# Attention head outputs: added by GpSimd from two ScalarE copies instead of by VectorE from PSUM

### What does this kernel compute?

```
q, k, v = (xs @ W.T + b for W, b in ((Wq, bq), (Wk, bk), (Wv, bv)))     # split in 8 heads of 64
energy = einsum('nhqd,nhkd->nhqk', q, k)
attn = softmax(energy / sqrt(64), axis=3)
out = einsum('nhql,nhld->nhqd', attn, v)
out = out.reshape(N, -1, C)                                             # [heads, queries, 64] read as [1024, 512]
x = x + (out @ Wo.T + bo).reshape(N, C, H, W)
```

### What does the change do?

Before, ScalarE copied the lower half of pO, with the bias, to OB in one instruction, and VectorE added the upper half, read from PSUM, in two instructions of 64 partitions, one for even and one for odd queries. Now, for chunks 0 to 14, ScalarE copies both halves to OB, each by two instructions that put even queries on partitions 0 to 63 and odd ones on 64 to 127. The lower half is copied in the step in which the chunk's product is finished, the upper half in the step after it, behind that step's exponential. GpSimd adds the two over 128 partitions in one instruction, another step later. Chunk 13 has all four copies in one step (59) and its sum in the next. Chunk 14, which GpSimd added before too (in two dependent instructions, from a copy that ScalarE made of the upper half), has its four copies in step 63. Chunk 15 stays with VectorE. The next product waits for the upper copy (a_otop) in place of the sum (a_o).

```diff
@@ memory
-                (72 * KB, "OB0", [D, 512], F32), (74 * KB, "OB1", [D, 512], F32),
+                (72 * KB, "OB0", [P, 2, CT, D], F32), (74 * KB, "OB1", [P, 2, CT, D], F32), (74 * KB, "OB_last", [D, 512], F32),
-                (64 * KB, "OTOP", [D, 512], F32),
+WHOLE_AT_ONCE = 13
@@ gpsimd_program
+    def head_output(ck):
+
+        h, parity = chunk_of(ck)
+        pool.wait_ge(S["a_otop"], ck + 1)
+        OB = M["OB"][ck % 2]
+        pool.tensor_tensor(OT[:, :, parity, h * D:(h + 1) * D], OB[:, 1], OB[:, 0], ALU.add).then_inc(S["a_o"], 1)
...
                 pool.tensor_tensor(HL[:, 1, :], QK[:, :], f32(HL[:, 0, :]), ALU.subtract).then_inc(S["a_proj_lo"], 1)
+            if g >= 2 and finished(g - 2) not in (None, WHOLE_AT_ONCE):
+                head_output(finished(g - 2))
+            if finished(g - 1) == WHOLE_AT_ONCE:
+                head_output(WHOLE_AT_ONCE)
...
         elif kind == "X":
 
-            pool.wait_ge(S["a_otop"], 1)
-            pool.wait_ge(S["a_obot"], g + 1)
-            h, parity = chunk_of(g)
-            rows = slice(h * D, (h + 1) * D)
-            top, bottom = (b[:, :].rearrange("d (a j two) -> d two j a", j=CT, two=2) for b in (M["OTOP"], M["OB"][g % 2]))
-            pool.wait_ge(S["a_norm"], STEPS)
-            pool.tensor_tensor(OT[0:D, :, parity, rows], top[:, 0], bottom[:, 0], ALU.add).then_inc(S["a_half"], 1)
-            pool.wait_ge(S["a_half"], 1)
-            pool.tensor_tensor(OT[D:P, :, parity, rows], top[:, 1], bottom[:, 1], ALU.add).then_inc(S["a_o"], 1)
+            head_output(g)
@@ tensor_program, values
             elif ck < NCH * HEADS - 1:
-                pe.wait_ge(S["a_o"], ck)
+                pe.wait_ge(S["a_otop"], ck)
@@ scalar_program
-    def bottom(ck):
+    def output_half(ck, bottom):
 
         h, _ = chunk_of(ck)
         act.wait_ge(S["a_pv"], ck + 1)
         if ck >= 2:
             act.wait_ge(S["a_o"], ck - 1)
-        act.activation(OB[ck % 2][:, :], output_bank(B, ck)[D:P, :], ACT.Identity, bias=b_v[D:P, h:h + 1])\
-           .then_inc(S["a_obot"], 1)
+        bank = output_bank(B, ck)[D:P, :] if bottom else output_bank(B, ck)[0:D, :]
+        bank = bank.rearrange("d (a j two) -> d two j a", j=CT, two=2)
+        for k in range(2):
+            there = OB[ck % 2][k * D:(k + 1) * D, 0 if bottom else 1]
+            if bottom:
+                last = act.activation(there, bank[:, k], ACT.Identity, bias=b_v[D:P, h:h + 1])
+            else:
+                last = act.activation(there, bank[:, k], ACT.Copy)
+        last.then_inc(S["a_obot" if bottom else "a_otop"], 1)
 
     def attend(g):
         if g + 1 < STEPS:
             exp(g + 1)
         if finished(g) is not None and g not in COPIES_FIRST and g < STEPS - 1:
-            bottom(finished(g))
+            output_half(finished(g), True)
+        if g >= 1 and finished(g - 1) not in (None, WHOLE_AT_ONCE):
+            output_half(finished(g - 1), False)
+        if finished(g) == WHOLE_AT_ONCE:
+            output_half(WHOLE_AT_ONCE, False)
@@ scalar_program, kind "X"
-            bottom(n)
             if n == 2 * HEADS - 2:
-                act.wait_ge(S["a_tr"], 2 * (STEPS - 1))
-                act.activation(M["OTOP"][:, :], pO[0:D, :], ACT.Copy).then_inc(S["a_otop"], 1)
+                output_half(n, True)
+                output_half(n, False)
+            else:
+                act.wait_ge(S["a_pv"], n + 1)
+                act.wait_ge(S["a_o"], n - 1)
+                act.activation(M["OB_last"][:, :], output_bank(B, n)[D:P, :], ACT.Identity,
+                               bias=b_v[D:P, HEADS - 1:HEADS]).then_inc(S["a_obot"], 1)
@@ vector_program, attend and lows: no head outputs any more (chunk 15's is called from the list)
-        if finished(g) is not None and g not in COPIES_FIRST and g < STEPS - 1:
-            head_output(finished(g))
...
-        if g in COPIES_FIRST:
-            head_output(finished(g))
```

More of the change, by code:

```diff
@@ L53 @@
     "a_proj", "a_proj_out", "a_proj_hi", "a_proj_lo", "a_qk",
-    "b_bias", "b_ohi", "b_olo", "b_olo_pool", "a_otop", "a_half", "b_y", "b_res", "b_tok", "b_copy", "b_stat", "b_aggr", "b_var", "b_root",
+    "b_bias", "b_ohi", "b_olo", "b_olo_pool", "a_otop", "b_y", "b_res", "b_tok", "b_copy", "b_stat", "b_aggr", "b_var", "b_root",
     "b_vec", "b_sel", "b_scale",
@@ L1064, in head_output @@
         top = output_bank(B, ck)[0:D, :].rearrange("d (a j two) -> d two j a", j=CT, two=2)
-        bottom = OB[ck % 2][:, :].rearrange("d (a j two) -> d two j a", j=CT, two=2)
+        bottom = M["OB_last"][:, :].rearrange("d (a j two) -> d two j a", j=CT, two=2)
         rows = slice(h * D, (h + 1) * D)
```

### Where does the old version spend its time?

How to read it: one execution, slowest core, us unless ns; L and a number is a source line. 1 busy time by engine, 2 the same in 40 slices (tenths; PEclk the granted TensorE clock), 3 DMA queues, 4 the chain that set the end, 5 groups by cost and what they waited for, 6 DMA issues and landing times.

```text
span 334.1 us, 4914 instructions; the slowest of 8 cores (331.1 to 334.1 us)
## 1 busy us (share of the span) xinstructions
PE 319.3 (96%) x1695; PEld 258.8 (77%) x1695; DVE 256.3 (77%) x508; ACT 221.2 (66%) x407; POOL 132.8 (40%) x129
## 2 busy tenths in 40 slices
PE   6899999999999999999999999989999999999993
PEld 5687888787878788888888888868788877757582
DVE  1688658978787778878878788898979798879552
ACT  1466436868677786876878768896666575456632
POOL 0323116243743552654554534574654343331200
PEclk9899999999999999999999999999999999999998
DMA  6920043003303224411410434358000000000006
GB/s 158 325 88 31 0 96 95 0 2 94 94 33 94 44 62 119 96 31 35 113 42 1 96 94 126 96 125 224 1 0 2 0 2 0 0 3 0 32 31 190
DMA packets 12313, 22.37 MB, mean 67 GB/s; under 512 B 1280, under 2 KB 3456, under 8 KB 12160
## 3 DMA queue, kind: packets, MB, share of 16 engines
q1 hardware_dynamic: 12288, 22.05, 25.1%
HBM read 9.46 MB, written 2.10 MB: 35 GB/s over the span
## 4 chain that ended last, share of the span: by engine, by line
PE 80%; DVE 10%; ACT 5%; DMA 2%; issue 2%; SPq 0%; ACTq 0%
PE pT L587 14%; PE pJ L559 9%; PE pO L603 8%; PE pO L604 8%; PE pS L577 8%; PE pS L576 8%; PE pJ L637 6%; PE pv L779 4%; PE pq L559 2%; DVE PL L1084 2%; DMA consts<-in_consts 2%; PE pv L730 1%; DVE OT L1068 1%; DVE OT L1067 1%; ACT OB L880 1%
## 5 line engine op out<-in xcount | busy, mean ns | idle before, releaser
L457 POOL TENSOR_SCALAR PR<-PR,rinv 128x1024 f32<-128x1024 f32 x64 | 72.0, 1125 | 113.5 <-DVE rinv L1058 113.5
L1084 DVE TENSOR_TENSOR PL<-pT,PH 128x512 fp32r<-128x512 f32 x128 | 82.2, 684 | 24.0 <-ACT PH L902 23.3
L902 ACT ACTIVATE PH<-pT 128x512 fp32r<-128x512 f32 x128 | 69.6, 596 | 42.2 <-PE pT L587 41.9
L1054 DVE TENSOR_REDUCE nmax<-pS 128x1 f32<-128x1024 f32 x64 | 78.0, 1218 | 11.8 <-PE pS L577 11.4
L871 ACT ACTIVATE PR<-pS,nmax 128x1024 f32<-128x1024 f32 x64 | 71.5, 1118 | 1.6 <-DVE nmax L1054 1.2
L587 PE MATMUL pT<-consts,PR 128*128 128x128 f32 x512 | 67.3, 274 | 2.7 <-DVE PL L1084 2.4
L587 PEld LDWEIGHTS pT<-consts,PR 128*128 128x128 f32 x512 | 58.8, 141 | 13.7 <-issue 4.8
L576 PE MATMUL pS<-KHL,QS 128*128 128x512 f32 x128 | 50.5, 395 | 0.2 <-ACT PR L871 0.2
L577 PE MATMUL pS<-KHL,QS 128*128 128x512 f32 x128 | 50.3, 393 | 0.0
L603 PE MATMUL pO<-PH,VS 128*128 128x512 f32 x120 | 48.7, 406 | 0.5 <-DVE OT L1068 0.5
L604 PE MATMUL pO<-PL,VS 128*128 128x512 f32 x120 | 47.3, 394 | 0.0
(11 more groups left out here) (208 smaller groups left out, 450.1 us busy)
## 6 DMA issues: line engine op xcount, KB each, us to landing
KHL<-HL SPq DMA_DIRECT2D x22, 256.0 KB, 3.6
QS<-HL SPq DMA_DIRECT2D x22, 128.0 KB, 3.0
X<-in_x_tokens SPq DMA_DIRECT2D x4, 512.0 KB, 9.6
raw_q<-in_wqk SPq DMA_DIRECT2D x8, 256.0 KB, 3.6
raw_wv<-in_wv SPq DMA_DIRECT2D x2, 512.0 KB, 8.2
KHL<-KHL SPq DMA_DIRECT2D x2, 512.0 KB, 4.3
raw_image<-in_wo SPq DMA_DIRECT2D x1, 1024.0 KB, 6.5
X<-in_x SPq DMA_DIRECT2D x2, 512.0 KB, 7.6
```

What stands on the lines that cost most here:

```text
L457: pool.tensor_scalar(PR[g % 2][:, :], PR[g % 2][:, :], M["rinv"][:, g:g + 1], 1.0, ALU.mult, ALU.mult)\
L902: act.activation(PH[ck % 2][:, 4 * half:4 * half + 4, (g % 4) * P:(g % 4 + 1) * P], pT[half][:, :].rearrange("p (k n) -> p k n", k=4), ACT ...
L1054: dve.tensor_reduce(nmax[:, g:g + 1], pS[g % 2][:, :], AX.X, ALU.max, negate=True).then_inc(S["a_max"], 1)
L1084: dve.tensor_tensor(PL[ck % 2][:, ks, qs], pT[half][:, :].rearrange("p (k n) -> p k n", k=4), f32(PH[ck % 2][:, ks, qs]), ALU.subtract).th ...
```

### How long did it take before?

| | before |
|---|---|
| median of 3 runs | 339.06 us |
| the profiled execution's own time | 335.88 us |
| its span on the slowest core | 334.1 us |
| spans of the 8 cores | 331.1 to 334.1 us |
| TensorE matmul busy | 319.3 us, 96% |
| VectorE busy | 256.3 us, 77% |
| ScalarE busy | 221.2 us, 66% |
| GpSimd busy | 132.8 us, 40% |
| chain of work that ended last | TensorE 80%, VectorE 10%, ScalarE 5% |

### What did the forecast say?

TensorE was taken to bound the attention stage. Losses of 1.15 us (step 48), 0.6 us (steps 59 and 63) and 0.8 us (GpSimd), less 1.0 us won, gave about +1.5 us: 340.5 us, range 337.0 to 342.5.

### What happened to the run time?

New time over old: 1.0146, so slower.

The changed kernel takes 344.14 us (median of 7 runs) where the kernel before takes 338.19 us (7 runs). The ratio is 1.0146, 95% interval 1.0115 to 1.0178: slower by 1.5%, or 4.9 us. Two of the seven runs of the changed kernel (379.45 and 351.96 us), in which cores of one die show a lower clock than the other cores, are left out of the ratio.

A forecast was written before the change was run, and what follows sets the result against it.

The forecast's parts named there:

- The sum of the prediction, +1.5 us: Whole kernel: 1.15 + 0.6 + 0.8 - 1.0, about +1.5 us; slower was given chance 0.45.
- VectorE off the path: Attention stage, 60 to 265 us: VectorE's removed adds are mostly off the path; about 1 us won at low parts.
- The gain is handed back in the same steps: Upper pairs in steps 8, 12, 16: no loss counted; 0.7 us more on ScalarE, free where it waits.
- Step 48: ScalarE has no slack there; the upper pair ahead starts TensorE's next values near 223.0 us: 1.15 us lost.
- The clock: Behind step 48's wait: no term for a clock fall; only the 1.15 us delay was counted.
- Step 59, with both pairs in one step, Step 63, the other one with both pairs: Both pairs together delay PH by about 0.3 us in this step.
- Steps 51 and 55: Lower pair, in the step where it is copied: 0.75 us against 0.68 us for one copy, so no loss.
- GpSimd: Steps 9 and 17: about 0.9 us more per chunk may delay a normalisation by 0.4 us, 0.8 us in all.

### Why the prediction had the right side and too small a size

The prediction said slower (chance 0.45), 340.5 us against 339.06 us, with a range of 337.0 to 342.5 us; the kernel took 344.14 us, 1.5% more than before (interval 1.2% to 1.8%). The main cause is ScalarE's copy of the upper half of pO in step 48. It stands ahead of TensorE's next values, in a step in which ScalarE is behind already, and made TensorE wait 2.07 us instead of 0.54 us. On five of eight cores the granted clock then fell from 1.00 to 0.5 for a while, which doubled the price. With this chunk alone put back to VectorE the loss fell from 1.46% to 0.70% (2.6 us back); with this chunk alone changed (and the last one that the change touches, which costs 0.05 us) the kernel was 0.55% slower.

The sum of the prediction, +1.5 us, failed in two steps above all: it left out the clock behind the wait (1.5 us on five cores), and it put the copies of the upper half at nothing in steps 8, 12 and 16, where they cost 1.9 us. It also mis-sized the copies in steps 48 and 59, and 0.8 us of the +1.5 us stood for a delay by GpSimd that cost nothing; without this term the forecast would have been 0.7 us. Below, a pair is the two copies of 64x256 that ScalarE makes of one half of pO, lower or upper, and a step starts with its first transposition.

**VectorE off the path: right.** The prediction took the work that left VectorE to be mostly off the path, with about 1 us to win where its adds held up the low parts. The steps 8, 12 and 16 did start 0.40 us earlier each, 1.2 us in all; of each 0.40 us, 0.22 to 0.24 us was a wait for the low part that is gone.

**The gain is handed back in the same steps: missed.** The prediction counted no loss for the upper pairs in steps 8, 12 and 16. There ScalarE's list also has a projection to copy, and it has no pause in which the copies could go. Step 8 on core 5 of the changed kernel:

```profile
80.58 1.10 PE L589 MATMUL pT<-consts,PR 128*128 128x128 f32 x8
...
81.25 0.75 ACT L889 ACTIVATE OB<-pO 64x256 f32<-64x256 f32 x2
...
82.15 0.47 PE L605 MATMUL pO<-PH,VS 128*128 128x512 f32 x1 [0.47 <-ACT OB L889]
```

The transpositions came 0.4 us earlier, and then TensorE waited 0.47 us for the upper pair. The next steps started 0.62 to 0.67 us later, so each such chunk lost 0.24 us net, 0.7 us for the three.

**Step 48: the right mechanism, the size too small.** The prediction gave step 48 a loss of 1.15 us, because the upper pair delays TensorE's next values; it cost 1.52 us on every core by the wait alone. The lower pair was mis-sized: 0.95 us, not the 0.75 us estimated from a copy of 128x256 out of another tile in 0.40 us, where the one copy of 64x512 before had taken 0.68 us. With the bias a copy of 64x256 takes 0.47 us, without it 0.375 us. So the exponential started 0.26 us later, and the upper pair with its start took 1.26 us more up to the first product. The Trainium skill's page "Perfetto Trace Analysis", section "Optimizing Scalar/DVE Operations", says that each instruction of ScalarE carries an overhead of its own, and that grouping into larger ones can help where the engine is saturated; this trace agrees, with 0.95 us for two halves against 0.68 us for the whole. The halves also read every eighth element where the whole reads them in order, and no run separates the two.

**The clock: missed.** The prediction priced the wait in step 48 by its length only. On cores 0, 2 and 5 that was enough (1.52 us); on cores 1, 3, 4, 6 and 7 matmuls that followed each other every 0.23 us did so every 0.43 us behind the wait, and the step cost 2.99 to 3.10 us. With this chunk put back the wait was 0.5 us again, and no core lost its clock in that stretch. The records show 1.00 and 0.5 only, 2.4 and 1.2 GHz. The Trainium skill's page "TensorE: Matmul & The Clock Gate", section "What's actually happening", has these same two states and none between; the trace agrees.

**Step 59, with both pairs in one step: the size too small.** The prediction let the two pairs of step 59 delay PH by 0.3 us; step 60 started 0.80 us later on all cores. Core 5 of the changed kernel:

```profile
271.60 0.95 ACT L887 ACTIVATE OB<-pO,consts 64x256 f32<-64x256 f32 x2 [1.43 <-PE pO L606]
272.58 0.77 ACT L889 ACTIVATE OB<-pO 64x256 f32<-64x256 f32 x2
273.37 0.60 ACT L1021 ACTIVATE raw_image<-pJ 128x512 f32<-128x512 f32 x1
273.86 1.08 ACT L915 ACTIVATE PH<-pT 128x512 fp32r<-128x512 f32 x2
...
275.32 1.16 PE L589 MATMUL pT<-consts,PR 128*128 128x128 f32 x8 [1.52 <-DVE PL L1099]
```

The four copies took 1.75 us where one of 0.69 us was, so PH came 1.06 us later; VectorE, freed of its adds, won back 0.26 us of that. TensorE waited 1.52 us for the low part, against 0.72 us before:

```profile
271.59 1.16 PE L587 MATMUL pT<-consts,PR 128*128 128x128 f32 x8 [0.72 <-DVE PL L1084]
```

**Steps 51 and 55: missed, 0.25 us each.** The prediction held that the longer lower pair costs nothing in the step in which it is copied. In steps 51 and 55 it stands ahead of the copy that frees the output projection's bank; 0.95 us instead of 0.68 us makes TensorE wait for it, 0.7 us in two waits against 0.2 us in one.

**Step 63, the other one with both pairs: forecast 0.3 us, measured 0.05 us.** PH came 0.57 us later there, but VectorE's next small instruction, which hangs on ScalarE's root behind PH, took 0.15 us instead of 0.68 us, and with it the delay was nearly gone.

**GpSimd: wrong.** 0.8 us was forecast, because its addition would delay the normalisation in steps 9 and 17. In the trace the normalisation did start 0.9 us later in step 9 and 0.4 us later in step 17, but there was room for it: steps 10 and 18 started 0.04 us later at most. With a second instruction of 0.40 us behind each addition step 10 started 0.35 us later, and the kernel took 1.72% more than before, within the noise of the changed kernel's 1.46%. The addition itself took 0.75 us, less than the 0.9 us taken for it.

The terms, as measured: -1.2 (steps 8, 12, 16) + 1.9 (behind them) + 1.5 (step 48) + 0.5 (steps 51 and 55) + 0.8 (step 59) + 0.05 = 3.6 us by waits, and 1.5 us more where the clock fell: 5.1 us, against 4.9 us by the ratio (3.9 to 6.0 us by its interval). That the two agree so well is in part luck: the time is the slowest core's, and before step 1 and behind step 63 the cores differ by -1.1 to +2.9 us between the two executions. With the chunks of the steps 8, 12, 16, 48 and 59 put back to VectorE, and the ten others left as changed, the kernel was 0.21% slower than before, and its interval (-0.07% to +0.48%) holds no change.

What the change is worth elsewhere was also seen: from step 20 to 47 seven chunks run the new way and no step is longer or shorter by more than 0.04 us on five of the eight cores; on the others a late transfer, which came before the change too, moved step 40. In such steps ScalarE waited before its copies to PH, as this line of the kernel before shows (its start, duration and, in brackets, the idle time before it):

```profile
140.30 1.09 ACT L902 ACTIVATE PH<-pT 128x512 fp32r<-128x512 f32 x2 [1.05 <-PE pT L587]
```

A pair of 0.75 us fits into that 1.05 us, but little is left of it. This is the same step of the changed kernel, on core 2:

```profile
139.88 1.09 ACT L915 ACTIVATE PH<-pT 128x512 fp32r<-128x512 f32 x2 [0.17 <-PE pT L589]
```

In the run with five chunks put back to VectorE this chunk still ran the new way; there a transfer held ScalarE up by 0.25 us two steps earlier, and the next step started 0.23 us late on core 2. TensorE was busy in all of the 20 us from 140 to 160 us of the kernel before and had no pause that a freed VectorE could have shortened, so 1.3 us less on VectorE for each chunk brought nothing either.

### What carries over to other kernels?

Moving work from one helper engine to another is priced step by step, not by the engines' mean load: ScalarE was busy 66% of the time here and still had no slack for five of the fifteen chunks, and these five made nearly all of the loss. Where an engine executes a list in order, look at what stands directly behind the new instruction, and whether the bottleneck waits for it; a buffer that the bottleneck is about to overwrite should be emptied by the engine that has slack in that very step, which may be another one in each stage. With five chunks on VectorE and ten on ScalarE and GpSimd the loss was gone within the noise; whether another place in ScalarE's list would have saved it too was not tried. The wait that grew by 1.5 us cost 3.0 us where the clock fell behind it, so a long single wait deserves more care than its length suggests.

### What did the runs show of the hardware?

- The same wait of 2.1 us, at the same place of three kernels, was followed by a half-speed clock on 5 of 8 cores of the changed kernel, on 5 of 8 with only the chunk of that step (and the last one) changed, and on 4 of 8 with a second GpSimd instruction for each chunk; with waits of 0.5 to 0.6 us there, in the kernel before and in two that had this chunk put back, it fell on none of 24. Behind the wait of 1.52 us ahead of step 60 it fell on none of the 24 cores that had it. So a part of the cost of such a wait changes from core to core and from run to run, and the slowest core decides.
- Halving a ScalarE copy from PSUM doesn't halve its time: 64x512 took 0.68 us with a bias and 0.59 us without (in the kernel before), 64x256 took 0.47 and 0.375 us. The copies of 64x512 read their elements in order and those of 64x256 every eighth, which was not tried apart.
- On GpSimd one addition over 128 partitions of 256 elements, from inputs that lie in order, took 0.75 us; before, two over 64 partitions with every eighth element took 1.10 and 1.12 us.
